# Value weights split in place for the first batch, and first key copies ahead of the store waits

### What is the reference?

```python
# layer 0: 8 heads of 64 channels
n = group_norm(x, gn_w, gn_b)                       # 32 groups, eps 1e-5
q, k, v = split(einsum('dc,bchw->bdhw', qkv_w, n))  # per head
attn = softmax(einsum('bnchw,bncyx->bnhwyx', q, k) / sqrt(512))
o = einsum('bnhwyx,bncyx->bnchw', attn, v)
x = x + einsum('dc,bchw->bdhw', out_w, o) + out_b
# layer 1: one head of 512 channels, q, k, v and output with biases
h = group_norm(x, gn_scale, gn_bias)                # eps 1e-6
x = x + wp @ (softmax(q(h).T @ k(h) / sqrt(512)) applied to v(h)) + bp
```

### What does the change do?

Group 2 (`V_GROUP`) is split straight into `w_a` and stored to DRAM from there; the later batch elements still load it. The first batch element loads no value weights. The folded product `M_G`, which was staged in `w_a`, is staged in the first half of `w_split`. The sync queue copies the first two key items ahead of its waits for the weight stores, and all other first items behind them and behind the wait for the store of `M_G`. TensorE waits for the value weights from the second batch element on.

```diff
+        V_GROUP = W_V // 4
+        def split_at(g):
+            return w_a if g == V_GROUP else both[:, g % 2]
 
         def staging(which, half):
-            return w_bc[half][:] if which == M_V else w_a[:, 2 * half:2 * half + 2]
+            return w_bc[half][:] if which == M_V else both[:, 0, 2 * half:2 * half + 2]
...
             def store(g):
                 sp.wait_ge(lo_done, g + 1)
-                sp.dma_start(scratch[:, 4 * g:4 * g + 4], f(both[:, g % 2])).then_inc(w_stored[g % 2], 16)
+                sp.dma_start(scratch[:, 4 * g:4 * g + 4], f(split_at(g)[:])).then_inc(w_stored[g % 2], 16)
...
             def hi(g):
                 act.wait_ge(loaded[g], 16)
-                if g >= 2:
+                if g >= 2 and g != V_GROUP:
                     act.wait_ge(w_stored[g % 2], 16 * (g // 2))
                 if g >= PAIR_GROUPS:
-                    nc.scalar.activation(both[:, g % 2, :, 0, :], raw[:, g], ACT.Copy).then_inc(hi_done, 1)
+                    nc.scalar.activation(split_at(g)[:, :, 0, :], raw[:, g], ACT.Copy).then_inc(hi_done, 1)
                     return
...
             def product_hi(which, half):
                 act.wait_ge(prod_done, PRODUCT_PARTS[which][half])
+                if which == M_G:
+                    act.wait_ge(w_stored[0], 16)
...
             def product_lo(n, which, half):
                 dve.wait_ge(prod_hi, n + 1)
-                if which == M_G:
-                    dve.wait_ge(m_stored, 32)
...
+            for n in FIRST[:2]:
+                copy_item(None, 0, n)
             for k in range(2):
                 sp.wait_ge(w_stored[k], 16 * (CHUNKS // 8))
-            for n in FIRST[:4]:
-                copy_item(None, 0, n)
             sp.wait_ge(g_stored, 32)
-            for c in range(4):
-                load_vo(c, W_V, v_loaded)
-            for n in FIRST[4:]:
+            for n in FIRST[2:]:
                 copy_item(None, 0, n)
...
                         if v == 0:
-                            pe.wait_ge(v_loaded[kt], b * 16 + 16)
+                            wait(pe, v_loaded[kt], b * 16)
```

More of the change, by code:

```diff
@@ L264, in lo @@
                 if g >= PAIR_GROUPS:
-                    nc.vector.tensor_tensor(both[:, g % 2, :, 1, :], raw[:, g], f(both[:, g % 2, :, 0, :]),
+                    nc.vector.tensor_tensor(split_at(g)[:, :, 1, :], raw[:, g], f(split_at(g)[:, :, 0, :]),
                                             ALU.subtract).then_inc(lo_done, 1)
```

### What did one profiled run look like?

The page is one execution under the profiler, slowest core; times in us unless marked ns, Lnnn a source line. Parts: engine busy times, 40 slices in busy tenths (PEclk is TensorE's granted clock), DMA queues, the critical chain, the costliest instruction groups (busy, mean ns, idle before and its releaser), DMA issues. The chain is left out here.

```text
span 3421.9 us, 59026 instructions
## 1 busy us (share of the span) xinstructions
PE 3364.7 (98%) x22656; PEld 3043.3 (89%) x22656; DVE 2063.2 (60%) x3485; ACT 1838.3 (54%) x3537; POOL 1098.6 (32%) x1044
## 2 busy tenths in 40 slices
PE   8999999999999999999999999999999999999999
PEld 5998898898898898899889889889999999989998
DVE  3786687587488488578668758743443434434333
ACT  2787588488488488578668748822222222222221
POOL 2345245245245334434524524512021120202200
PEclk9999999999999999999999999999999999999999
DMA  9343433433532533524343343231121211112101
GB/s 346 93 105 99 133 93 97 142 84 89 161 87 75 154 94 86 160 77 108 102 126 100 91 147 81 70 134 56 56 75 38 74 50 62 64 48 75 50 25 38
DMA packets 203191, 329.08 MB, mean 96 GB/s; under 512 B 23584, under 2 KB 154784, under 8 KB 200864
## 3 DMA queue, kind: packets, MB, share of 16 engines
q1 hardware_dynamic: 202912, 325.30, 32.3%
HBM read 178.41 MB, written 46.14 MB: 66 GB/s over the span
## 5 line engine op out<-in xcount | busy, mean ns | idle before, releaser
L1186 POOL TENSOR_SCALAR probs<-probs,inverse 128x1024 f32<-128x1024 f32 x512 | 576.3, 1126 | 1103.5 <-DVE inverse L1101 1103.5
L1105 DVE TENSOR_TENSOR pt_lo<-turn,pt_hi 128x512 fp32r<-128x512 f32 x1024 | 700.8, 685 | 97.0 <-ACT pt_hi L1000 76.7
L1000 ACT ACTIVATE pt_hi<-turn 128x512 fp32r<-128x512 f32 x1024 | 611.5, 597 | 147.5 <-PE turn L858 128.3
L992 ACT ACTIVATE probs<-slot,neg_max 128x1024 f32<-128x1024 f32 x512 | 569.8, 1113 | 206.6 <-DVE neg_max L1095 206.6
L858 PE MATMUL turn<-tables,probs 128*128 128x128 f32 x4096 | 618.0, 273 | 27.8 <-POOL probs L1186 18.4
L1095 DVE TENSOR_REDUCE neg_max<-slot 128x1 f32<-128x1024 f32 x512 | 619.2, 1211 | 1.2
L858 PEld LDWEIGHTS turn<-tables,probs 128*128 128x128 f32 x4096 | 487.4, 141 | 114.2 <-POOL probs L1186 25.2
L874 PE MATMUL mix<-pt_hi,vt 128*128 128x256 f32 x2048 | 494.2, 322 | 0.9 <-DVE stage L1075 0.2
L874 PE MATMUL mix<-pt_lo,vt 128*128 128x256 f32 x2048 | 410.5, 281 | 0.0
L1698 POOL TENSOR_SCALAR probs<-probs,inverse 128x1024 f32<-128x1024 f32 x64 | 71.9, 1124 | 915.8 <-DVE inverse L1617 915.8
L874 PEld LDWEIGHTS mix<-pt_lo,vt 128*128 128x128 f32 x2048 | 315.2, 189 | 0.0
(11 more groups left out here) (160 smaller groups left out, 6767.0 us busy)
## 6 DMA issues: line engine op xcount, KB each, us to landing
q_both<-stage SPq DMA_DIRECT2D x496, 128.0 KB, 2.4
x_in<-x SPq DMA_DIRECT2D x88, 512.0 KB, 4.3
w_b<-w_split_dram SPq DMA_DIRECT2D x64, 512.0 KB, 4.2
w_a<-w_split_dram SPq DMA_DIRECT2D x64, 512.0 KB, 4.8
k_both<-stage SPq DMA_DIRECT2D x256, 64.0 KB, 2.0
x_in<-x SPq DMA_DIRECT2D x64, 256.0 KB, 4.0
probs<-x SPq DMA_DIRECT2D x32, 512.0 KB, 4.0
x<-probs SPq DMA_DIRECT2D x32, 512.0 KB, 5.5
```

Of the source, the lines that this page charges most:

```text
L992: nc.scalar.activation(probs[:, k, :], slot[:, r.slot(("S", i, e)), :], ACT.Exp, bias=neg_max[:, k:k + 1], accum_out=total[:, k:k + 1]).th ...
L1000: nc.scalar.activation(pt_hi[:, a], turn[:, a % 2], ACT.Copy).then_inc(turn_hi, 1)
L1105: nc.vector.tensor_tensor(pt_lo[:, a], turn[:, a % 2], f(pt_hi[:, a]), ALU.subtract).then_inc(turn_lo, 1)
L1186: nc.gpsimd.tensor_scalar(probs[:, k, :], probs[:, k, :], inverse[:, k:k + 1], 1.0, ALU.mult, ALU.mult).then_inc(probs_ready, 1)
```

### What were the times without the change?

| | us |
|---|---|
| median of 3 runs (lowest, highest) | 3424.42 (3422.54, 3425.76) |
| the profiled execution's own time | 3424.2 |
| its span | 3421.9 |
| TensorE (PE) busy | 3364.7 (98%) |
| VectorE (DVE) busy | 2063.2 (60%) |
| ScalarE (ACT) busy | 1838.3 (54%) |
| GpSimd (POOL) busy | 1098.6 (32%) |

### Did it help?

The kernel needs nearly the same time, 0.24% less.

| | before | after |
|---|---|---|
| median of 11 runs (lowest, highest), us | 3424.89 (3422.54, 3427.72) | 3416.95 (3415.16, 3418.17) |
| span of the profiled execution, us | 3421.9 | 3414.9 |
| its own time, us | 3424.2 | 3416.95 |
| first projection starts, us | 55.95 | 53.68 |
| first scores start, us | 84.31 | 77.50 |

The kernel became faster: the ratio of the times is 0.9976, with a 95% interval from 0.9968 to 0.9984. The medians differ by 7.9 us; the two profiled spans by 7.0 us, of which 6.8 us are there when the first scores start.

The account below looks back on a forecast made before the run. TensorE, busy 98% of the run, was taken as the bound, with only its start gap to win: first scores at 78.8 instead of 84.3 us save 5.5 us, so 3424.4 - 5.5 = 3418.9 us, range 3416.6 to 3421.6.

Parts of the forecast that it names:

- a full TensorE carries it to the end: Whole run: TensorE is busy 98%, so only the start gap can be won; 5.5 us saved there reaches the end.
- held by copies and no longer by weights: Ahead of the first scores: they need all four key copies, so they start at about 78.8 us.
- the early first key copies bring almost nothing: Start of the copies: almost no gain, since projection feeds them just before 60 us anyway.
- the scores would start at 78.8 us: First scores: last key copy issued at 76.4 us lands 2 to 3 us later; 84.3 - 78.8 = 5.5 us gained.
- The query copies were to begin at 66.5 us: Sync queue: product store's second half, issued at about 55.0 us, takes 11.5 us to land; before, they started at 65.8.
- The sixteen issues: Sync queue, from the query copies on: sixteen copy issues at 0.65 us each, ending at 77.0 us.
- a gain within 0.2%: Whole kernel: time within 0.2% of before, chance 0.74; a gain of over 0.2% needs 6.9 us, chance 0.22.
- Its best case: Gap ahead of the first scores: if the store lands earlier, the gain can reach 7.6 us (3416.8 us).
- Its slower rival: First scores: query copies land so late that scores wait until after 84.3 us, clock falls: 3426 us; slower by over 0.2%: 0.04.

### Why was the prediction right in its range and short in its size?

The main cause of the measured gain is that the load of the value weights no longer stands in the sync queue ahead of the last two key items, and that TensorE no longer waits for it. The load had held TensorE in two ways whose ends lay less than 2 us apart in the kernel before. TensorE waited 5.6 us in all for the weights (4.1 us of it in one piece) and worked at a lower clock behind that, so its first scores began at 84.3 us. Behind the load, the last key copy landed only at 82.7 us, so without that wait the scores would still have been held until then. This was tried: with the load put back into the changed kernel, its data unused, TensorE waited for no value weights, but 5.9 us for key copies; the scores began at 82.2 us, the granted clock was 0.50 behind the wait, and the kernel took 3424.6 us, as before. With the same load behind the copies it took 3417.1 us, against 3416.95 us for the changed kernel. Taking away the wait for the data alone brought nothing. A kernel in which TensorE waits for the load and only its place is changed was not run.

The prediction's mechanism, point by point:

- It said that the gain is the time by which the first scores start earlier, and that a full TensorE carries it to the end. That holds: from the first scores to the end of the span it was 3337.6 us before and 3337.4 us after. Where the clock behind the wait was lower it was longer: 3340.1 us with the load put back unused.
- It said that the scores would then be held by copies and no longer by weights. They wait 1.80 us for a key copy in the trace. With the product staged elsewhere, so that the query copies didn't wait for its store, the wait went, the scores began 1.35 us earlier and the time was 3414.98 us; part of this is that the store itself landed about 1 us earlier in that trace.
- It said that the early first key copies bring almost nothing. Alone they gave 3423.4 us against 3424.6 us, ratio 1.0 (0.999 to 1.0009); without them the changed kernel took 3416.55 us.
- It said that the scores would start at 78.8 us, a gain of 5.5 us. The step that was mis-sized is this start. The query copies were to begin at 66.5 us, from the issue of the second half of the product's store at 55.0 us and a landing time of 11.5 us; it was issued at 52.8 us and took 12.6 us, so they began at 65.5 us. The two errors partly cancelled. The sixteen issues were right (10.4 us forecast; from 65.49 us to 75.85 us measured), and the last key copy, issued at 75.3 us and not at 76.4 us, landed 2.0 us later, so that the scores began at 77.5 us and not at 78.8 us. So the gain at the scores was 6.8 us; the medians differ by 7.9 us, and the interval of the ratio leaves 5.5 to 11 us open.
- It gave 3418.9 us with a range of 3416.6 to 3421.6 us. The measured 3416.95 us lies in the range, near its low end. It held a gain within 0.2% for likeliest (0.74); the measured one is 0.24%, with an interval (0.16% to 0.32%) that holds 0.2%. The medians differ by 2.4 us more than was forecast, and 1.3 us of that is the earlier last key copy; with these alone the gain would be 6.8 us, just within 0.2% (6.85 us). Its best case, a gain of 7.6 us, came from 13.3 us less 5.5 us of matmuls, which is 7.8 us; this touches that case by 0.2 us and the forecast not at all.
- Its slower rival, the query copies so late that the scores come after 84.3 us, didn't happen. What came nearest was the kernel with the load put back unused: 5.90 us of wait, scores from 82.2 us at a lower clock, and no gain left.

The Trainium skill's page "DMA: Bandwidth & Descriptors", section "Queues, rings and completion order", says that on each DMA engine the descriptors of a queue are consumed in ring order. The traces agree: the copies of the last two key items took a median of 6.0 us to land with the 2 MB put back ahead of them, and 2.0 us without.

A rival for the size was that the change also shortens the preparation, since the projections began 2.3 us earlier in the trace after. The runs speak against it: they began at 53.5 us in a kernel whose preparation was untouched (the kernel before with the early key copies alone) and which gained nothing measurable, and at 55.45 us in one that had the new preparation, no early key copies and the whole gain (3416.55 us). An earlier start is mostly absorbed: between two traces that differ by 2.5 us in it the scores moved by 0.6 us, and between two others 1.8 us moved them by 0.4 us. Where the start comes from stays open. All five traces with the early key copies have it at 53.5 to 53.8 us and both without them at 55.5 and 56.0 us, but the difference is already there more than 20 us ahead of these copies: the matmuls that make the product start at 30.7 to 31.6 us in the five and at 33.3 and 33.8 us in the two.

What stays open: the 1.1 us between the gain in the medians (7.9 us) and that at the first scores (6.8 us) is within the interval. From the second scores to the end of the span the seven profiled executions lie between 3332.0 and 3335.4 us, so a remainder of this size appears without any edit there, and no run tells whether it is more than that spread.

### What carries over to other kernels?

Where an engine waits for a load, ask what is queued behind that load as well: the wait for its data and the lateness of what follows can end almost together, and then only taking the load out of the queue, or moving it behind what is needed first, pays. Price an edit by what the next stage needs last; here the bound moved from the weights to a copy, which could be read from the issue rate (0.65 us each) and the landing times before the change was run. A landing time read from one trace has slack: the second half of the product's store, issued behind other stores, took 11.4 to 12.7 us to land in the seven traces, and issued at 52.5 to 52.9 us in five of them it landed at 64.4 to 65.3 us. A bound that hangs on it is not known to better than about 1 us.

### What did the runs show of the hardware?

- Small copies issued behind stores still in flight gained only a part of the time by which they were issued sooner. The last copy of the first key item was issued at 60.0 us in the changed kernel and took 6.1 us to land; in the kernel before it was issued at 62.6 us and took 4.6 us. So 2.6 us of earlier issue gave 1.1 us of earlier landing. The next user of the staging tile began right behind it, at 66.20 us, and TensorE waited 1.93 us there (0.90 us in the kernel before).

```profile
66.20 0.38 ACT L972 ACTIVATE pt_hi<-mix 128x256 fp32r<-128x256 f32 x1 [3.49 <-DMA w_c<-pt_hi]
```

- A wait can cost more than its length. Ahead of the first scores 1.80 us were followed by a granted clock of 1.00 in the changed kernel's profiled execution, and 1.83 us in the kernel with the load behind the copies by 0.50 (the upper of the two levels is 2.4 GHz, the lower 1.2 GHz), which took 1.6 us more until the second scores (6.26 against 4.66 us). The idle time at the staging tile some 10 us earlier was 1.93 us in the first and 3.13 us in the second; whether that decided it, no run tells. The Trainium skill's page "TensorE: Matmul & The Clock Gate", Part 1, says that the clock gate follows how busy the array has been recently; with equal waits and different clocks, these two traces show that the wait ahead alone doesn't tell which level follows.
